# Graph-attention block pair: additive masks moved from matmuls to the vector engine, and three pieces of work reordered

### What does this kernel compute?

```python
def gat_heads(x, adj, W, a):                 # W: [H, F, O]
    Wh = einsum('bnf,hfo->bhno', x, W)
    f1 = einsum('bhno,ho->bhn', Wh, a[:, :O]); f2 = einsum('bhno,ho->bhn', Wh, a[:, O:])
    e = f1[:, :, :, None] + f2[:, :, None, :]
    e = where(e > 0, e, 0.01 * e)            # leaky ReLU
    e = where(adj > 0, e, -1e9)
    return einsum('bhnm,bhmo->bhno', softmax(e), Wh)

h = elu(gat_heads(x, adj, W_heads, a_heads))         # 4 heads of 256
out = elu(gat_heads(concat_heads(h), adj, W_out[None], a_out[None])[:, 0])
y = relu(out @ w1 + b1) @ w2 + b2 + out
x = layernorm(x + layernorm(y) * gamma + beta)
# second block: attention with 8 heads of 32, scores where adj == 0 set to -inf
q, k, v = heads(x @ Wq.T + bq), heads(x @ Wk.T + bk), heads(x @ Wv.T + bv)
o = softmax(where(adj == 0, -inf, q @ k.T / sqrt(32))) @ v
x = layernorm(x + merge(o) @ Wo.T + bo)
```

### What does the change do?

The mask products of both additive layers leave the tensor engine, and the first of the remaining products starts the accumulation. DVE adds the mask behind the leaky ReLU, one 128x128 block at a time, with the running minimum of the negated sum; the exponentials therefore take scale -1. In addition: on DVE `qk_minus_max(0)` moves behind `y2`, `hid_low` and `gat_low_1`; on ACT the output rows of stage E move behind `x1_t_high`, the second layer's sum and `gat_exp_0`; the split of gat2 into high and low parts moves from the end of stage B's iteration to the start of stage D's next one, on ACT behind the slopes, on DVE between the two halves of the leaky maximum.

```diff
--- before.py
+++ after.py
@@ -204,7 +204,7 @@
         qk_p = sb("qk_p", [P, RT, OB, G, P])
         qk_max = sb("qk_max", [P, RT, OB * G])
         qk_pt = sb("qk_pt", [P, RT, OB, G, P])
-        gap = sb("gap", [P, 2])
+        gap = sb("gap", [P, 5])
         qk_sum = sb("qk_sum", [P, RT, OB * G])
         qk_rec = sb("qk_rec", [P, RT, OB * G])
         mha_t = parts("mha_t", [P, KC, G, P])
@@ -416,10 +416,9 @@
                         pe.wait_ge(*read(f"add_scores_{hp}", it))
                         ps = at(f"add_scores_{hp}")
                         by_graph = ps[:].rearrange("p (h b m) -> p b h m", h=2, b=G)
-                        pe.matmul(ps[:], ident_b[:], mask4[:].rearrange("p a n -> p (a n)"), start=True, stop=True)
                         for b in range(G):
                             pe.matmul(by_graph[:, b], f_t[:, b, :], pick_r[:, 2 * hp:2 * hp + 2, :],
-                                      start=False, stop=False, skip_group_check=True)
+                                      start=(b == 0), stop=False, skip_group_check=True)
                         for h in range(2):
                             mm = pe.matmul(ps[:, h * G * P:(h + 1) * G * P], pick_r[:, HA + 2 * hp + h, :],
                                            f_t[:].rearrange("p b n -> p (b n)"), start=False, stop=True,
@@ -583,10 +582,8 @@
                     pe.wait_ge(*read("add2_scores", it))
                     ps = at("add2_scores")
                     pe.wait_ge(dve_done["f2_t_ready"], n_b)
-                    pe.matmul(ps[:, 0:G * P], ident_b[:], mask4[:, 0:G, :].rearrange("p a n -> p (a n)"),
-                              start=True, stop=True)
                     pe.matmul(ps[:, 0:G * P], pick2_r[:, 1, :], f2_t[:].rearrange("p b n -> p (b n)"),
-                              start=False, stop=True, skip_group_check=True).then_inc(pe_done["add2_scores_done"], 1)
+                              start=True, stop=True).then_inc(pe_done["add2_scores_done"], 1)
                 if C:
                     qk_probs_transposed(1)
                 if X:
@@ -671,13 +668,17 @@
                         act.wait_ge(pe_done[f"add_scores_done_{hp}"], n_a)
                         act.activation(flat(add_p[:, 2 * hp:2 * hp + 2], "h b m"), at(f"add_scores_{hp}")[:], ACT.Copy,
                                        scale=SLOPE).then_inc(act_done[f"slope_{hp}"], 1)
+                if D:
+                    act.wait_ge(dve_done["gat2_ready"], n_d)
+                    act.activation(gat2_gp[0][:], gat2_g, ACT.Copy).then_inc(act_done["gat2_high"], 1)
 
 
                 def add_exp(hp):
                     act.wait_ge(dve_done[f"add_max_{hp}"], n_a)
                     for j in range(hp * HA // 2 * G, (hp + 1) * HA // 2 * G):
                         t = add_p[:, j // G, j % G, :]
-                        a = act.activation(t, t, ACT.Exp, bias=add_max[:, j:j + 1], accum_out=add_sum[:, j:j + 1])
+                        a = act.activation(t, t, ACT.Exp, bias=add_max[:, j:j + 1], scale=-1.0,
+                                           accum_out=add_sum[:, j:j + 1])
                     a.then_inc(act_done[f"add_exp_{hp}"], 1)
 
                 if A:
@@ -761,6 +762,19 @@
                     act.wait_ge(pe_done["v_done"], n_c)
                     act.activation(v_s[:].rearrange("p b h d -> p (b h d)"), at("v")[:], ACT.Copy)\
                         .then_inc(act_done["v_ready"], 1)
+                if D:
+                    act.wait_ge(pe_done["x1_t_done"], n_d)
+                    act.activation(x1_t[0][:].rearrange("p k b n -> p (k b n)"), at("x1_t")[:], ACT.Copy)\
+                        .then_inc(act_done["x1_t_high"], 1)
+                if B:
+                    act.wait_ge(pe_done["add2_scores_done"], n_b)
+                    for b in range(G):
+                        a = act.activation(add2_z[:, b], at("add2_scores")[:, b * P:(b + 1) * P], ACT.Identity,
+                                           bias=wh2[:, b, F:F + 1])
+                    a.then_inc(act_done["add2_sum_f"], 1)
+                if A:
+                    act.wait_ge(pe_done["gat_done_0"], n_a)
+                    act.activation(gat_e[:, 0, :], at("gat_0")[:], ACT.Exp, bias=-1.0).then_inc(act_done["gat_exp_0"], 1)
                 if E:
                     par = g["E"].base % 2
                     act.wait_ge(pool_done["shift2_ready"], n_e)
@@ -770,19 +784,6 @@
                         a = act.activation(out_s[:, par, b], y2[:, par, b], ACT.Identity, bias=shift2[:, b:b + 1],
                                            scale=rstd2[:, b:b + 1])
                     a.then_inc(act_done["out_ready"], 1)
-                if D:
-                    act.wait_ge(pe_done["x1_t_done"], n_d)
-                    act.activation(x1_t[0][:].rearrange("p k b n -> p (k b n)"), at("x1_t")[:], ACT.Copy)\
-                        .then_inc(act_done["x1_t_high"], 1)
-                if B:
-                    act.wait_ge(pe_done["add2_scores_done"], n_b)
-                    for b in range(G):
-                        a = act.activation(add2_z[:, b], at("add2_scores")[:, b * P:(b + 1) * P], ACT.Identity,
-                                           bias=wh2[:, b, F:F + 1])
-                    a.then_inc(act_done["add2_sum_f"], 1)
-                if A:
-                    act.wait_ge(pe_done["gat_done_0"], n_a)
-                    act.activation(gat_e[:, 0, :], at("gat_0")[:], ACT.Exp, bias=-1.0).then_inc(act_done["gat_exp_0"], 1)
                 if it.first(1):
                     act.wait_ge(prepared["out_scores_copied"], 1)
                     act.activation(wo_w[0][:], stage_wo, ACT.Copy).then_inc(prepared["wo_high"], 1)
@@ -795,7 +796,7 @@
                 if B:
                     act.wait_ge(dve_done["add2_max_ready"], n_b)
                     for b in range(G):
-                        a = act.activation(add2_p[:, b], add2_p[:, b], ACT.Exp, bias=add2_max[:, b:b + 1],
+                        a = act.activation(add2_p[:, b], add2_p[:, b], ACT.Exp, bias=add2_max[:, b:b + 1], scale=-1.0,
                                            accum_out=add2_sum[:, b:b + 1])
                     a.then_inc(act_done["add2_exp"], 1)
                 if A:
@@ -830,9 +831,6 @@
                     act.wait_ge(pe_done["gat2_done"], n_b)
                     act.activation(gat2_e.rearrange("p k b n -> p (k b n)"), at("gat2")[:], ACT.Exp,
                                    bias=-1.0).then_inc(act_done["gat2_exp"], 1)
-                if B:
-                    act.wait_ge(dve_done["gat2_ready"], n_b)
-                    act.activation(gat2_gp[0][:], gat2_g, ACT.Copy).then_inc(act_done["gat2_high"], 1)
 
             iterations(act, body)
 
@@ -958,16 +956,28 @@
                     dve.tensor_tensor(b1_c[:], b1_c[:], bank["d1"][:, 512:512 + KC], ALU.subtract)\
                         .then_inc(prepared["b1_ready"], 1)
                     dve.wait_ge(prepared["b1_ready"], 1)
-                if A:
-                    for hp in range(HA // 2):
-                        dve.wait_ge(act_done[f"slope_{hp}"], n_a)
-                        p2 = flat(add_p[:, 2 * hp:2 * hp + 2], "h b m")
-                        dve.tensor_tensor(p2, at(f"add_scores_{hp}")[:], p2, ALU.max)\
-                            .then_inc(dve_done[f"leaky_{hp}"], 1)
-                        dve.wait_ge(dve_done[f"leaky_{hp}"], n_a)
-                        dve.tensor_reduce(add_max[:, hp * HA // 2 * G:(hp + 1) * HA // 2 * G],
-                                          add_p[:, 2 * hp:2 * hp + 2].rearrange("p h b m -> p (h b) m"), AX, ALU.max,
-                                          negate=True).then_inc(dve_done[f"add_max_{hp}"], 1)
+
+                def leaky_max(hp):
+                    dve.wait_ge(act_done[f"slope_{hp}"], n_a)
+                    p2 = flat(add_p[:, 2 * hp:2 * hp + 2], "h b m")
+                    dve.tensor_tensor(p2, at(f"add_scores_{hp}")[:], p2, ALU.max)\
+                        .then_inc(dve_done[f"leaky_{hp}"], 1)
+                    dve.wait_ge(dve_done[f"leaky_{hp}"], n_a)
+                    dve.memset(gap[:, 2 + hp:3 + hp], 0.0)
+                    for j in range(hp * HA // 2 * G, (hp + 1) * HA // 2 * G):
+                        p = add_p[:, j // G, j % G, :]
+                        d = dve.tensor_tensor_reduce(out=p, in0=p, in1=mask4[:, 0, :], scale=-1.0, scalar=3e38, op0=ALU.add,
+                                                     op1=ALU.min, accum_out=add_max[:, j:j + 1])
+                    d.then_inc(dve_done[f"add_max_{hp}"], 1)
+
+                if A:
+                    leaky_max(0)
+                if D:
+                    dve.wait_ge(act_done["gat2_high"], n_d)
+                    dve.tensor_tensor(flat(gat2_gp[1][:], "k b n"), flat(gat2_g, "k b n"),
+                                      flat(gat2_gp[0][:], "k b n").bitcast(F32), ALU.subtract).then_inc(dve_done["gat2_low"], 1)
+                if A:
+                    leaky_max(1)
 
```

(27 more changed lines are left out.)

### Where does the old version spend its time?

The page is one execution under the profiler, slowest core; times in us unless marked ns, Lnnn a source line. Parts: engine busy times, 40 slices in busy tenths (PEclk is TensorE's granted clock), DMA queues, the critical chain, the costliest instruction groups (busy, mean ns, idle before and its releaser), DMA issues.

```text
span 1155.4 us, 27130 instructions
## 1 busy us (share of the span) xinstructions
PE 1096.5 (95%) x9688; PEld 1017.0 (88%) x9688; DVE 908.4 (79%) x2735; ACT 889.1 (77%) x2733; POOL 387.1 (34%) x496
## 2 busy tenths in 40 slices
PE   6889999999999999999999999999999999999874
PEld 5778999999999999999999999999999999999763
DVE  2557788888888888888888888888888888888753
ACT  4457778878887887888788788877877887788654
POOL 1333234232333433233343333334323233342321
PEclk9999999999999999999999999999999999999987
DMA  8000010000000000000000000000000000000000
GB/s 266 20 19 20 1 29 29 29 1 29 28 27 27 27 27 4 23 27 27 27 27 27 12 15 27 27 27 27 27 23 4 27 27 27 27 18 20 10 11 18
DMA packets 27874, 32.34 MB, mean 28 GB/s; under 512 B 2694, under 2 KB 23434, under 8 KB 27578
## 3 DMA queue, kind: packets, MB, share of 16 engines
q1 hardware_dynamic: 27184, 31.47, 8.8%
q10 hardware_dynamic: 650, 0.34, 0.1%
HBM read 23.41 MB, written 8.39 MB: 28 GB/s over the span
## 4 chain that ended last, share of the span: by engine, by line
PE 42%; DVE 38%; issue 7%; ACT 7%; POOL 5%; DMA 0%; DVEq 0%; POOLq 0%; ACTq 0%
PE b L383 17%; PE d L560 7%; DVE d L978 5%; PE d L383 5%; DVE stats L935 3%; PE b L646 3%; PE b L625 3%; DVE add_p L965 3%; DVE qk_max L978 3%; DVE qk_p L1013 3%; POOL rstd L858 2%; DVE add_p L1032 2%; DVE gat_gp_low L996 2%; DVE add_max L968 2%; ACT out_s L770 2%
## 5 line engine op out<-in xcount | busy, mean ns | idle before, releaser
L708 ACT ACTIVATE qk_p<-d,qk_max 128x128 f32<-128x128 f32 x512 | 179.3, 411 | 3.4 <-DVE qk_max L978 3.4
L879 POOL TENSOR_TENSOR h_res<-h_res,b_r 128x256 f32<-128x256 f32 x64 | 46.8, 752 | 305.2 <-ACT h_res L699 305.2
L383 PE MATMUL b<-wo_w_high,gat_gp_high 128*128 128x258 f32 x512 | 145.0, 283 | 2.5 <-DVE add_p L965 2.5
L856 POOL TENSOR_TENSOR vare<-mv,eps 128x2 f32<-128x2 f32 x96 | 62.2, 648 | 252.3 <-DVE mv L942 252.3
L383 PE MATMUL b<-wo_w_high,gat_gp_low 128*128 128x258 f32 x512 | 144.2, 282 | 0.0
L383 PE MATMUL b<-wo_w_low,gat_gp_high 128*128 128x258 f32 x512 | 144.1, 282 | 0.0
L718 ACT ACTIVATE wh<-d 128x1024 f32<-128x1024 f32 x64 | 65.7, 1027 | 93.1 <-PE d L383 93.1
L904 POOL TENSOR_TENSOR gat_gp_low<-gat_g,gat_gp_high 128x1024 fp32r<-128x1024 f32 x32 | 77.1, 2409 | 170.9 <-ACT gat_gp_high L803 170.9
L978 DVE CUSTOM_DVE_ANT_0 d<-d,mask 128x128 f32<-128x128 f32 x512 | 130.5, 331 | 2.0 <-issue 2.0
L560 PE MATMUL d<-add_pt,wh 128*128 128x128 f32 x1024 | 128.0, 278 | 3.2 <-ACT wh L718 3.2
L708 ACT ACTIVATION_READ_ACCUMULATOR qk_p<-d,qk_max 128x1 f32 x512 | 128.8, 252 | 0.0
(11 more groups left out here) (182 smaller groups left out, 3574.5 us busy)
## 6 DMA issues: line engine op xcount, KB each, us to landing
x_in<-in_xT SPq DMA_DIRECT2D x32, 256.0 KB, 3.1
x_res<-in_x SPq DMA_DIRECT2D x32, 256.0 KB, 3.2
out_x<-out_s SPq DMA_DIRECT2D x32, 256.0 KB, 2.2
gat_g<-in_W_headsT SPq DMA_DIRECT2D x1, 1024.0 KB, 5.2
wh<-in_W_heads SPq DMA_DIRECT2D x2, 512.0 KB, 7.9
qk_p<-in_W_outT SPq DMA_DIRECT2D x1, 1024.0 KB, 10.8
shared<-in_W_out SPq DMA_DIRECT2D x1, 1024.0 KB, 13.2
qk_pt<-in_w SPq DMA_DIRECT2D x2, 256.0 KB, 8.9
```

The costliest lines, as they stand in the source:

```text
L383: mm = pe.matmul(dst, lhs[a][k], rhs[b][k], start=(k == 0 and i == 0), stop=(k == n - 1 and i == 2))
L708: a = act.activation(qk_p[:, r, ob, b, :], at(f"qk_scores_{half}")[:, j * P:(j + 1) * P], ACT.Exp, bias=mx[:, j:j + 1], scale=-1.0, accum_ ...
L856: pool.tensor_tensor(vare[:], var, eps[:], ALU.add).then_inc(vare_ready, 1)
L879: p = pool.tensor_tensor(h_res[:, b], h_res[:, b], b2_r[:], ALU.add)
```

### How fast was the old version?

| | |
|---|---|
| median of 3 executions | 1158.05 us (1155.63 to 1159.9) |
| profiled execution | 1157.43 us |
| its span | 1155.4 us |
| PE busy | 1096.5 us, 95% |
| DVE busy | 908.4 us, 79% |
| ACT busy | 889.1 us, 77% |
| POOL busy | 387.1 us, 34% |
| mean granted TensorE clock | 0.988 |

### What happened to the run time?

The kernel now needs 5.1% more time.

| | before | after |
|---|---|---|
| median | 1157.96 us | 1216.16 us |
| profiled span | 1155.4 us | 1212.6 us |
| PE busy | 1096.5 us, 95% | 1100.5 us, 91% |
| DVE busy | 908.4 us, 79% | 926.3 us, 76% |
| ACT busy | 889.1 us, 77% | 892.2 us, 74% |

The ratio is 1.0507, with a 95% interval of 1.0489 to 1.0525: slower by 58 us. The product starts 32 times; each of the 31 distances between its starts grew, by 1.45 to 1.90 us and by 52.8 us in all (of the spans' 57.2), so the loss is much the same in every pass. The granted clock is 1.00 in mid-kernel in both traces (430 to 930 us).

A forecast was written before the change was run, and what follows sets the result against it. The matmuls were taken to bound the kernel, with ACT as partner, at about 33.5 us per two-graph iteration. 1158 + 27 x 0.75 - 3 = 1175 us, range 1140 to 1192; slower by over 0.5% had chance 0.65.

The forecast's parts named there:

- the output rows in ACT's gapless stretch: On ACT behind x1_t: the 1.0 us rows lengthen the run from 7.55 to 8.55 us, add_pt about 0.5 us late for the product.
- the maximum queued behind the wait for hid_high: On DVE, qk_minus_max(0) behind hid_low: exponentials end at 583.6, so wh_0, started at 583.10 before, comes 0.5 us later.
- the end of the maximum: On DVE, qk_minus_max(0) forecast to end at 580.8 instead of 577.4 us; ACT started qk_exp at 579.39 before.
- 0.5 us for each wait: Tensor engine: second layer's product about 0.5 us late behind add_pt, wh_0 0.5 us late; together up to +1.0 us an iteration.
- the emptier iterations at the ends: Iterations at either end of the kernel: claimed to keep their mask saving, about 3 us in all.
- the sum had 0.49: ACT's run behind x1_t: x1_t ends near 560.85, the run takes 8.55 us, so add_pt lands at 569.4.
- the halving: The second part, wh_0's 0.5 us delay, was halved as less certain, giving 0.75 us per iteration instead of 1.0.
- the count of 27: Some 27 full iterations in mid-kernel, each taken to lose 0.75 us.
- a saving of 0.5 us: Tensor engine: mask products of 512, 512 and 256 columns, at 0.23 us per 512 columns, go from each iteration.
- DVE's extra work, at 0.8 us: DVE: eight per-block adds with minimum cost 2.0 us against 1.4 for two reductions; with the second layer +0.8 us.
- The other side: Alternative case: misjudged slack hides both waits; mask products and pause ahead of q save 0.8 us x 30, time 1134 us.
- the pause ahead of q: Tensor engine: a pause of about 0.3 us ahead of q was claimed to go.

### Why the direction was right and the size wrong

**The main cause.** The two moves made the kernel slower. Alone, in the kernel before, they took it from 1157 to 1218.41 us; the whole change took it to 1216.16; the whole change without them ran in 1152.68. The first move: half of the eight-head attention's masked maximum (`qk_minus_max(0)`) now stands behind hid_low on DVE, the low part of the feed-forward's hidden layer, and waits there with it for ACT's hid_high (1.26 us of idle DVE each iteration). ACT therefore idles 1.6 us before the attention exponentials, and the PSUM bank that they read comes free 1.1 us late for wh_0, the tensor engine's product of another group's x with W_heads. The second move: the output rows, 1.0 us on ACT, stand ahead of the copy of the transposed probabilities that mha_t, the product of these with v, needs; it costs the tensor engine 0.95 us. In the changed kernel, undoing the first alone gave 42 us, undoing the second alone 18 us, both together 63.5 us. Moving the maximum up by just two pieces, ahead of that wait and of the two subtractions behind it, gave 41 us, nearly as much as putting it back: the order around one wait decides, not the amount of work. How the wait and the two subtractions (1.75 us) share the 41 us was not measured apart; by the rows 1.26 of ACT's 1.60 us is the wait, an estimate.

This agrees with the Trainium skill, "PSUM — Partial Sum Buffer", section "Engine vs sequencer instructions", which calls the ScalarE, VectorE and GpSimdE queues strict FIFO: here DVE idled 1.26 us in front of hid_low although the scores that the queued maximum needs had been in PSUM for 3.7 us when it fell idle.

**Which waits come: right.** The prediction named both, by the same chain: the output rows in ACT's gapless stretch, and the maximum queued behind the wait for hid_high. It put the end of the maximum 11.9 us behind the second layer's product; ACT's exponentials started 12.0 us behind it.

**How much the two waits cost: this step failed.** The prediction worked out 0.5 us for each wait, 1.0 us net per iteration, then took 0.75 because the second wait seemed less certain, over 27 iterations, and let the emptier iterations at the ends save 3 us. Measured: 1.70 us net. Each wait came to 0.77 us: from the x1_t transposes to the second layer's product 9.33 us instead of 8.56, and from there to wh_0 14.95 instead of 14.18; the rest, some 0.16 us, arose behind wh_0. The same loss by its parts, from the PE timelines of both kernels: mask products -0.54; ahead of ffn1, the first feed-forward product, which now waits for the low part of gat2, +0.2 to 0.3; ahead of wh_0 +1.1, and +0.2 in the products and transposes behind that gap; ahead of mha_t +0.95; pauses ahead of q and of the second feed-forward product -0.2 to -0.3.

Three things were too small. First, the steps from one engine to the next were left out: ACT began 0.64 us after the start of the x1_t transposes where the sum had 0.49, the product came 0.15 us behind the end of add_pt where the sum had nothing (its own rows show 0.14), and wh_0 came 2.96 us behind the start of the exponentials where it had 2.75; with the 0.1 us by which the exponentials were later, that is 0.6 of the missing 0.7 us. Second, the halving had no row behind it, though it explains only 7 of the 41 us missed. Third, the count of 27 took iterations with all stages live, and the ends were to save 3 us. The starts of the second layer's product lie in all 31 distances 1.45 to 1.90 us further apart, and the stretches ahead of the first and behind the last grew by 4.4 us together: the emptier iterations lost as well.

**What bounds the kernel: only half right.** The prediction said that the matmuls bound it, with ACT as partner, and counted the mask products as a saving of 0.5 us wherever no new wait hid it. They did leave 0.54 us, but with the masks alone moved to DVE the kernel took 1175.95 us, 18 more than before. DVE stood on the chain of waits of the kernel before for 38%, next to the tensor engine's 42%. With the masks alone, DVE's extra 0.5 us delayed y2 (stage E's projection plus its residual) by 0.52 us; the h_t transposes need the PSUM bank that y2 reads, and the second feed-forward product needs hid_low behind it, and that product came 0.52 us later too. The prediction did price DVE's extra work, at 0.8 us (some 0.6 in the timelines: 0.25 in each half, 0.1 in the second layer), but named no wait that it ends in.

**The later split of gat2: not priced at all.** It was worth 23 us: with masks and split, without the two moves, 1152.68 us; with the masks alone, 1175.95. Half of the leaky maximum fills the 0.70 us in which DVE waited for gat2_high, which pays for the masks' DVE work, against 0.2 us ahead of ffn1.

**The other side.** The prediction gave 1134 us if both waits were hidden. With the two moves undone the kernel ran in 1152.68 us: the pause ahead of q stays as long as the output rows stay where they were (3.7 us in 15 iterations), and ffn1 waits for the split. So 0.29 us per iteration was saved and not 0.8. That value of the masks and the split together is small but measured: ratio 0.9949, interval 0.9931 to 0.9967.

Left open: whether the split alone, with the masks left on the tensor engine, would gain; it was not run.

### What carries over to other kernels?

When a piece of work moves on an in-order engine, ask which wait it now stands behind, and whose start depends on its end; write both times relative to one anchor in the iteration, and read the step from one engine to the next from rows as well (0.10 us from ACT's copy to mha_t, 0.15 us from add_pt to its product). In this kernel a move that filled idle time ahead of a wait was worth 23 us, while 0.54 us of work saved on the tensor engine in each iteration, paid for on DVE, gained nothing; and 1.0 us of work put into a gapless stretch of ACT cost 0.95 us. Where two engines stand on the chain with 42% and 38%, look for the wait in which work shifted from one to the other will end before counting it as saved; and once a chain of waits is worked out from rows, its sum should be kept whole rather than halved for doubt.

### What did the runs show of the hardware?

DVE's add with minimum went faster on SBUF than in place on PSUM: 128x128 blocks of add_p, in SBUF, start 0.21 us apart, those of the attention scores in PSUM 0.25. Groups of the kernel with the masks alone, DVE, 430 to 930 us:

```profile
L984 DVE CUSTOM_DVE_ANT_0 d<-d,mask 128x128 f32<-128x128 f32 x236 | 60.1, 327 | 0.0
...
L969 DVE CUSTOM_DVE_ANT_0 add_p<-add_p,mask 128x128 f32<-128x128 f32 x120 | 27.7, 287 | 1.3
```

The Trainium skill, "VectorE: DVE Perf Modes", section "Rules for kernel authors", calls tensor_reduce the slowest DVE operation and suggests restructuring. Here the reduction of 512 columns took 0.69 us, and in its place the four adds with minimum took 0.25 us more in the timeline, with the mask included; the trade was not free on DVE, and what it saved on the tensor engine was 0.54 us per iteration.

A gap of the tensor engine did not always cost just its length: behind the gap ahead of wh_0 the first 512-column product took 0.34 us to the next instead of 0.23, at a granted clock of 1.00. The gap ahead of mha_t cost nothing further: its 32 matmuls took 1.01 us to the next group with and without it. And 0.32 us also stands, in both kernels, where such a product follows transposes without a gap, so a gap is not the only thing that does this.
